# Second expert stage: six experts' rows gathered ahead of the first scatter, and the last block closed without the queue drain

## The edit

GpSimd issues 18 gathers (experts 0 to 5) ahead of the first scatter, where it issued 12. The other six follow in twos, two behind the scatters of each of experts 0, 1 and 2. The block is opened with `no_gpsimd_drain=True`, as the four blocks before it already are.

```diff
+GATHERED_FIRST = 6
...
-        block = ctx.enter_context(nc.Block())
+        block = ctx.enter_context(nc.Block(no_gpsimd_drain=True))
...
-            def gather(e):
-                for c in range(ST):
-                    n = rows_of(c)
-                    pool.indirect_dma_start(x_rows[0:n, ST * e + c, :], None, A["h_rows1"],
-                                            bass.IndirectOffsetOnAxis(M.from_row[0:n, ST * e + c:ST * e + c + 1], 0)).then_inc(x_in[e], 16)
+            def gather(n):
+                rows = rows_of(n % ST)
+                pool.indirect_dma_start(x_rows[0:rows, n, :], None, A["h_rows1"],
+                                        bass.IndirectOffsetOnAxis(M.from_row[0:rows, n:n + 1], 0)).then_inc(x_in[n // ST], 16)
...
-            for e in range(3):
-                gather(e)
+            at = ST * GATHERED_FIRST
+            for n in range(at):
+                gather(n)
             for e in range(E):
-                if e + 3 < E:
-                    gather(e + 3)
                 scatter(e)
+                for n in range(at, min(at + 2, NSLOT)):
+                    gather(n)
+                at = min(at + 2, NSLOT)
```

## What the kernel has to compute

```python
capacity = max(1, int(CF * N / E))          # CF 1.25, N 2048, E 8: 320 rows for an expert
topw, topi = jax.lax.top_k(probs, K)        # K = 2
...
disp = jnp.zeros((E, capacity + 1, D), x.dtype).at[se, pos].set(xf[st])
disp = disp[:, :capacity]
g = jnp.einsum('ecd,edf->ecf', disp, wg)    # D 128, F 512
u = jnp.einsum('ecd,edf->ecf', disp, wu)
eo = jnp.einsum('ecf,efd->ecd', jax.nn.silu(g) * u, wd)
gathered = eo[se, jnp.minimum(pos, capacity - 1)]
contrib = gathered * (sw * keep.astype(x.dtype))[:, None]
out = jnp.zeros_like(xf).at[st].add(contrib)
...
x = x + gb * out
```

## Where the time went without the edit

| what | value |
|---|---|
| time, median of 3 | 842.76 us (842.66 to 843.54) |
| profiled execution: its own time / its span | 845.94 / 844.1 us |
| first gather issue of this stage starts | 743.81 us |
| VectorE writes the result rows of expert 0 / expert 1 from | 767.67 / 775.84 us (step 8.17 us) |
| result rows of expert 5 / 6 from | 812.45 / 820.00 us |
| gather, issue to landing, min / median / max | 2.7 / 3.2 / 3.6 us |
| scatter, issue to landing, min / median / max | 2.9 / 3.3 / 3.8 us |
| GpSimd busy, 808 to 834 us | 17.46 of 26 us |

### One profiled run, no edit

How to read it: one execution, slowest core, us unless ns; L and a number is a source line. 1 busy time by engine, 2 the same in 40 slices (tenths; PEclk the granted TensorE clock), 3 DMA queues, 4 the chain that set the end, 5 groups by cost and what they waited for, 6 DMA issues and landing times. The chain is left out here.

```text
span 844.1 us, 16783 instructions
## 1 busy us (share of the span) xinstructions
PE 669.3 (79%) x6416; PEld 342.2 (41%) x6419; DVE 579.4 (69%) x1127; ACT 423.5 (50%) x870; POOL 255.6 (30%) x327
## 2 busy tenths in 40 slices
PE   3867899888558579899999999999988825549991
PEld 2435569877534012322323223333434511136660
DVE  5677664333383999999989999999965358843330
ACT  2341324444326009897979999988886610002120
POOL 2391426777545930000000000000110010054763
PEclk9885799999969569999999999999998856759996
DMA  6001414655333970000000100001002040013421
GB/s 192 0 1 41 149 42 130 166 152 156 101 113 121 132 87 1 7 4 6 2 6 3 32 7 5 7 7 32 9 8 80 26 140 35 1 30 94 108 29 16
DMA packets 31904, 48.10 MB, mean 57 GB/s; under 512 B 8305, under 2 KB 14897, under 8 KB 31826
## 3 DMA queue, kind: packets, MB, share of 16 engines
q1 hardware_dynamic: 22258, 33.52, 13.0%
q0 software_dynamic: 8992, 12.47, 8.8%
q10 hardware_dynamic: 576, 1.05, 0.3%
HBM read 35.77 MB, written 11.30 MB: 56 GB/s over the span
## 5 line engine op out<-in xcount | busy, mean ns | idle before, releaser
L1716 ACT ACTIVATE probs<-st 128x512 f32<-128x512 f32 (+1 forms) x576 | 298.2, 572 | 98.9 <-PE st L1527 71.6
L1642 DVE TENSOR_REDUCE chunk_max<-max 128x2 f32<-128x1024 f32 x192 | 223.2, 1216 | 12.2 <-PE max L1481 10.9
L1548 PE MATMUL o_acc<-probs,v_all 128*9 128x256 f32 (+1 forms) x2688 | 173.1, 350 | 5.7 <-ACT xc_s L1708 3.8
L1481 PE MATMUL max<-kop,qop 48*128 48x512 bf16 (+3 forms) x576 | 101.6, 370 | 21.5 <-DVE chunk_max L1642 18.0
L1745 POOL CAST max_parts<-neg_max 128x16 bf16<-128x16 f32 x16 | 3.3, 204 | 301.4 <-DVE neg_max L1653 301.4
L1527 PE MATMUL st<-qop,kop 51*128 51x512 bf16 (+1 forms) x448 | 85.0, 376 | 6.0 <-ACT probs L1716 4.7
L1548 PEld LDWEIGHTS o_acc<-probs,v_all 128*9 128x9 f32 x2688 | 47.3, 90 | 87.6 <-issue 44.4
L1935 ACT ACTIVATE act_g<-g_ps 128x320 f32<-128x320 f32 x32 | 14.0, 438 | 117.9 <-PE u_ps L1895 117.9
L1527 PEld LDWEIGHTS st<-qop,kop 51*128 51x128 bf16 x448 | 21.7, 93 | 86.8 <-ACT probs L1716 81.1
L1481 PEld LDWEIGHTS max<-kop,qop 48*128 48x128 bf16 x576 | 27.4, 95 | 66.3 <-DVE chunk_max L1642 39.4
L818 PE MATMUL hid<-x_slots,w 128*128 128x128 f32 x312 | 43.5, 283 | 13.1 <-issue 12.8
(11 more groups left out here) (327 smaller groups left out, 1068.6 us busy)
## 6 DMA issues: line engine op xcount, KB each, us to landing
w<-in_wx SPq DMA_DIRECT2D x39, 258.0 KB
qk_parts<-parts_sb SPq DMA_DIRECT2D x8, 384.0 KB, 2.5
w_all<-in_wx SPq DMA_DIRECT2D x8, 320.0 KB, 4.8
qop<-qk_parts POOLq DMA_DIRECT2D x36, 64.0 KB, 6.9
h_rows<-hn SPq DMA_DIRECT2D x8, 256.0 KB, 2.3
wgt<-in_wg SPq DMA_DIRECT2D x8, 256.0 KB
wup<-in_wu SPq DMA_DIRECT2D x8, 256.0 KB
wdn<-in_wd SPq DMA_DIRECT2D x8, 256.0 KB
```

The source lines that it names most:

```text
L1481: last = pe.matmul(bank[:, a, k * width:(k + 1) * width], S.qop[rows(a), 2 * i + p, blk(4 * g + r, 128)], S.kop[rows(a), 2 * i + p, TB * c ...
L1548: last = pe.matmul(o_ps[32 * j:32 * j + VW, start:stop], S.v_all[:, tile, QUAD * i + j, :], probs[:, s % NPROBS, j, start - back:stop - ba ...
L1642: dve.tensor_reduce(own[:, r, 2 + c, p, :], bank[:, :, :], AX.X, ALU.max).then_inc(chunk_done, 1)
L1716: act.activation(probs[:, s % NPROBS, j, off:TB], st_ps[n % 3][:, off:TB], ACT.Exp, scale=DK ** -0.5).then_inc(st_free, 1)
```

## Expected

The prediction took GpSimd's order of issue to bound the middle of the stage. 842.76 us less 3.8 us for the gathers' order and 2.5 us for the drain gave 836.4 us, range 832.0 to 839.5 us.

## On the chip

Faster: a run takes 1.3% less time than it did.

The changed kernel takes 833.61 us (median of 4, 831.73 to 835.55) beside 843.15 us before (842.66 to 848.42): a ratio of 0.9867, 95% interval 0.9827 to 0.9908. The medians lie 9.5 us apart; the ratio on the 842.76 us from which the forecast set out gives 831.6 us.

The account below looks back on a forecast made before the run.

Parts of the forecast that it names:

- The order of the gathers: Middle of the stage: expert 5's gathers wait behind expert 1's scatters; moving six gathers forward saves 3.8 us.
- The end of the stage: Scatters after expert 4: results pace them, and the last step, expert 6's to expert 7's, stays at 6.94 us.
- The drain: Tail after the last scatter issue: leaving out the drain saves 2.5 us, guessed between nothing and 6 us.
- The way to a slower kernel: Eighteen gathers choke their queue, first scatters start 8 us late, close costs the same: 845 us; chance of slower 0.04.

## Review

### Why the prediction was wrong about the size

**The order of the gathers: as forecast.** The forecast was that GpSimd's order of issue held back expert 5's rows, that TensorE's wait and the slower products behind it cost 3.8 us, and that six gathers more would fit into GpSimd's idle time ahead of the first scatter. The wait was gone in every kernel with the gathers moved, and the results of expert 3 followed those of expert 2 by 8.23 us instead of 11.96 us. Behind the wait the granted clock was 0.91 before, between 790 and 808 us, and 1.00 after: the slower products were there, and are gone. From the first gather to the end of the last scatter issue the two kernels with the old order take 89.90 and 90.63 us, and the five with the new order and all scatters 85.73 to 86.96 us (mean 86.42 us): 3.8 us between the means, as summed. The issue of a gather stayed at 0.9 us; the idle time fell from 9.46 to 2.44 us.

**The end of the stage: as forecast.** The forecast was that from expert 4 on the results pace the scatters, and only the last expert's scatters wait for the landing of those before. After the change GpSimd waits 2.90, 3.00 and 2.40 us for the results of experts 4, 5 and 6. The row of expert 6 that the forecast read names the landing of expert 5's scatters, not the results, as what ended the wait; the two came close together, for the scatter starts 1.62 us behind the first of its results in both kernels. The step from the first scatter of expert 6 to that of expert 7 was forecast to stay at 6.94 us; it is 6.91 us.

**The drain: the step that failed.** The drain is the step for GpSimd at the close of a block that `no_gpsimd_drain=True` leaves out. The forecast had it in the tail of the span, but put this term of its sum at 2.5 us, "a guess between nothing and 6 us", out of a tail of 8 to 9 us without work. The drain costs 8.3 us: the tail behind the last scatter issue is 10.4 us with it, both in the kernel before and with the gathers moved alone, and 2.1 us without it, both in the changed kernel and with the drain taken off alone. The data have landed some 1.5 us behind the last issue in either case, so of the 8.9 us that lay behind the landing all but 0.6 us went with the drain. With 8.3 us in its place the sum is 842.76 less 3.8 and 8.3, 830.7 us; measured were 833.61 us as a median, of four executions between 831.73 and 835.55 us, and 831.6 us by the ratio, a little below the range that was given.

**The main cause of the gain is therefore the drain.** Taken off alone, with the gathers in their old order, it gave a ratio of 0.9894 (interval 0.9844 to 0.9944); the gathers moved alone gave 0.9977 (0.9941 to 1.0013), a gain that only the traces show apart from nothing. Together they multiply to 0.9871, and both at once measured 0.9867.

**What the guess overlooked.** The trace before had rows for a close without the drain: the block of the first layer's experts also ends with GpSimd's scatters, and there the next block's loads start 1.33 us after the last issue (227.56 to 228.89 us), while VectorE goes on even earlier:

```profile
226.59 0.97 POOL L967 DMA_INDIRECT y_two<-y_rows,to_row  x1 [0.57 <-POOLq L654]
226.98 0.27 DVE L1126 MEMSET v_all<- 128x256 f32 x1 [0.67 <-PEq L654]
228.89 1.76 SPq L1021 DMA_DIRECT2D xc_s<-y_two  x4
```

Set against that, the tail of 10.4 us left some 9 us for the drain and for whatever else only the end of a program does. An upper bound of 6 us on the drain had no row behind it.

**The way to a slower kernel did not come about.** That was the case in which the eighteen gathers choke their queue, the first scatters start 8 us late, and the close takes as long without the drain. The data of a gather landed after 2.6 us at the median (3.2 us before), the first scatter started 1.15 us behind its results (1.14 us before), and the close was 8.3 us shorter.

### What to carry to other kernels

A stretch at the end of a span with no engine and no transfer at work still belongs to somebody: bound it by difference against another block of the same kernel that closes without the suspected step, and then leave the step out by itself. A drain of GpSimd's queue was exposed time in both blocks where GpSimd is the last engine at work, for it began only when GpSimd arrived, held up the other engines at the boundary inside the program, and shows in no row of this profile. In this kernel SyncE, the engine that issues the weight loads, waits by semaphore until the last scatters have landed, so the output does not rest on the drain. Where executions scatter by more than the effect, count from an instruction at the start of the changed stage: the 3.8 us of the gathers were plain from there, and lost in the interval of the times.

### What the runs showed of the hardware that was not expected

- The drain added 8.3 us to the end, and shows in the profile as no busy engine and no DMA. When GpSimd first waited for the last scatters to land, the tail grew by 1.7 us, from 10.4 to 12.2 us: the drain does not wait for data in flight but runs beside them, so a wait put ahead of it only delays it.
- Its price is not one constant. At the end of the first expert block it kept the next loads 5.4 us back; with that early drain in the program the late one's tail was 8.6 us, not 10.4 us; with 640 packets fewer in the software queue it was 9.8 us (one execution each). What the price goes with stays open.
- The Trainium skill, in GPSIMD Engine Reference, section 2.1 Instruction dispatch, tells of a load of about 6 us without a visible instruction at the first call to a freshly loaded GpSimd kernel. As a cost paid once by the first drain, it would have left, as an estimate, 10.4 less 6 us, under 5 us of tail, to the second of two drains in one program; 8.6 us were measured, so such a load is not what the drain's price is made of, unless it is paid again by each.
- A block closed without the drain did not hold the other engines for GpSimd: in the changed kernel VectorE began the block behind the first layer's experts at 223.67 us, while GpSimd issued its last scatter from 223.28 to 224.25 us.
